# An f16 out projection in two parts, with the gate applied in the bank

## The diff under test

`wo_sb` and `heads_t` are replaced by f16 pairs (a high part and the rest). The weights are loaded once, scaled by a power of two from the sum of their squares, and split before the loop. ScalarE writes the high part of the turned heads, VectorE the rest. A product of the out projection becomes three f16 products. The gate and the scales are multiplied into the bank by VectorE before it adds the tile. GpSimd scales no weights. The column of ones beside the values is no longer scaled.

```diff
         wv_lo = sb("wv_lo", [PART, KT, H, N], F16)
-        wo_sb = sb("wo_sb", [PART, 2, NP // 2, D], F32)
+        wo_hi = sb("wo_hi", [PART, NP, D], F16)
+        wo_lo = sb("wo_lo", [PART, NP, D], F16)
         xin = sb("xin", [PART, NQ, D], F32)
...
         heads = sb("heads", [PART, NQ, 2 * N], F32)
-        heads_t = sb("heads_t", [PART, NP, P], F32)
+        heads_hi = sb("heads_hi", [PART, NP, P], F16)
+        heads_lo = sb("heads_lo", [PART, NP, P], F16)
 
         def view(tensor, first, n):
             return tensor[:].rearrange("p q k -> p (q k)")[:, 2 * first:2 * (first + n)].bitcast(F32)
 
         wmod_sb = view(p_lo, 0, KT * 6 * D).rearrange("p (t m) -> p t m", t=KT)
         wv_raw = view(p_lo, KT * 6 * D, KT * H * N).rearrange("p (t h n) -> p t h n", t=KT, h=H)
-        heads_flat = heads_t[:].rearrange("p t n -> p (t n)")
-        w16_all = heads_flat[:, 0:H * KT * 2 * N].bitcast(F16).rearrange("p (h s t m) -> p h s t m", h=H, s=2, t=KT)
-        wqk_raw = heads_flat[:, H * KT * 2 * N:2 * H * KT * 2 * N].rearrange("p (t h a n) -> p t h a n", t=KT, h=H, a=2)
+        w16_all = heads_hi[:].rearrange("p t n -> p (t n)").rearrange("p (h s t m) -> p h s t m", h=H, s=2, t=KT)
+        wqk_raw = heads_lo[:].rearrange("p t n -> p (t n)").bitcast(F32).rearrange("p (t h a n) -> p t h a n", t=KT, h=H, a=2)
+        wo_raw = view(p_hi, 4 * P, NP * D).rearrange("p (t d) -> p t d", t=NP)
         w_flat = p_hi[:].rearrange("p q k -> p (q k)")[:, 4 * P:8 * P]
...
 
-            def load_wo(b, a):
-                if b > 0:
-                    sp.wait_ge(ms_full, filled("O", b - 1, a, NQ - 1))
-                rows = w_o[a * (NP // 2) * PART:(a + 1) * (NP // 2) * PART, :]
-                sp.dma_start(wo_sb[:, a], rows.rearrange("(t p) d -> p t d", p=PART)).then_inc(wo_ld[a], 16)
-
             def load_gate(b):
                 if b > 0:
-                    sp.wait_ge(wo_ok[1], b)
+                    sp.wait_ge(x1_ok, b * NQ)
                 sp.dma_start(gate_bc[:], mods_dram[b, 0:D].partition_broadcast(PART)).then_inc(gate_ld, 16)
...
             load_x(0)
+            sp.dma_start(wo_raw, w_o.rearrange("(t p) d -> p t d", p=PART)).then_inc(wo_ld, 16)
             sp.wait_ge(mod_ok, 14)
...
                         store_x1(b - 1, 1)
-                    load_wo(b, 1)
                 if t == 13 and b > 0:
                     store_h2(b - 1, 1)
                 if t == 14:
                     load_x1(b, 1)
-                if t == 15 and b + 1 < B:
-                    load_gate(b + 1)
+                if t == 10 and b > 0:
+                    load_gate(b)
                 if g + 2 < G:
...
 
-            def scale_wo(b, a):
-                pool.wait_ge(wo_ld[a], 16 * (b + 1))
-                pool.wait_ge(gate_ld, 16 * (b + 1))
-                nc.gpsimd.tensor_tensor(wo_sb[:, a], wo_sb[:, a], gate_bc[:].unsqueeze(1).to_broadcast([PART, NP // 2, D]),
-                                        ALU.mult).then_inc(wo_ok[a], 1)
-
             def norm_row(b, q):
...
                             h2_shift_row(b - 1, q0 + j - 3)
-                if t == 8:
-                    scale_wo(b, 0)
-                if t == 14:
-                    scale_wo(b, 1)
             for p in range(4):
...
                                  accum_out=w_sum[:, 1:2]).then_inc(w_sum_ok, 1)
+            act.wait_ge(wo_ld, 16)
+            act.wait_ge(w_sum_ok, 2)
+            nc.scalar.activation(w_flat[:, 0:NP * D], wo_raw.rearrange("p t d -> p (t d)"), ACT.Square,
+                                 accum_out=w_sum[:, 2:3]).then_inc(w_sum_ok, 1)
 
...
                     act.wait_ge(w16_st, 16)
-                nc.scalar.activation(heads_t[:, pg % NP, half_cols(half)], ms_ps[:], ACT.Copy).then_inc(ms_free, 2)
+                nc.scalar.activation(heads_hi[:, pg % NP, half_cols(half)], ms_ps[:], ACT.Copy).then_inc(thi_ok, 1)
 
...
                     act.wait_ge(pv_mm, 4 * ((n - RP) // NQ + 1))
+                if n == NQ:
+                    act.wait_ge(wo_ok, 2)
                 act.wait_ge(exp_ok, n + 1)
...
             crow(0)
+            nc.scalar.activation(wo_hi[:], wo_raw, ACT.Copy, scale=scales[:, 3:4]).then_inc(wo_ok, 1)
             act.wait_ge(mods_st, 32)
...
 
+            n_turned = [0]
+
+            def heads_low(pg, half):
+                n_turned[0] += 1
+                dve.wait_ge(thi_ok, n_turned[0])
+                nc.vector.tensor_tensor(heads_lo[:, pg % NP, half_cols(half)], ms_ps[:], heads_hi[:, pg % NP, half_cols(half)],
+                                        ALU.subtract).then_inc(ms_free, 2)
+
+            def tail_heads_low(half):
+                dve.wait_ge(tail_turned, half + 1)
+                nc.vector.tensor_tensor(heads_lo[:, NP - 1, half_cols(half)], tail_turn(half), heads_hi[:, NP - 1, half_cols(half)],
+                                        ALU.subtract).then_inc(tail_low, 1)
+
+            n_gated = [0]
+
+            def gate(bank):
+                n_gated[0] += 1
+                nc.vector.scalar_tensor_tensor(out=bank[:, 0:D], in0=bank[:, 0:D], scalar=out_back[:, 0:1], in1=gate_bc[:],
+                                               op0=ALU.mult, op1=ALU.mult).then_inc(gated, 1)
+                dve.wait_ge(gated, n_gated[0])
+
             def add_out(b, a, q):
                 dve.wait_ge(ms_full, filled("O", b, a, q))
+                dve.wait_ge(gate_ld, 16 * (b + 1))
+                gate(ms_ps)
                 if a == 0:
...
                 dve.wait_ge(tail_mm, 2 + q + 1)
+                gate(tail_out(q))
                 nc.vector.tensor_tensor(x1_sb[:, q, :], tail_out(q)[:, 0:D], x1_sb[:, q, :], ALU.add).then_inc(x1_ok, 1)
...
             crow(0)
+            dve.wait_ge(wo_ok, 1)
+            nc.vector.scalar_tensor_tensor(out=wo_lo[:], in0=wo_raw, scalar=scales[:, 3:4], in1=wo_hi[:],
+                                           op0=ALU.mult, op1=ALU.subtract).then_inc(wo_ok, 1)
 
             for g in range(G):
                 b, t = divmod(g, H)
                 more = g + 1 < G
                 if more:
                     reduce_max(g + 1, 0)
+                if turned_early(g) is not None:
+                    heads_low(turned_early(g), 1)
                 if b + 1 < B:
...
                     reduce_max(g + 1, 5)
+                if turned_late(g) is not None:
+                    heads_low(turned_late(g), 0)
                 if g > 0:
...
                 collect(G - 1, p, tail_pv(p))
+            for half in range(2):
+                tail_heads_low(half)
             for q in range(QH + 2):
...
 
+            def out_product(bank, i, q, first, last):
+                nc.tensor.matmul(bank, heads_hi[:, i, tile_cols(q)], wo_hi[:, i, :], start=first, stop=False)
+                nc.tensor.matmul(bank, heads_hi[:, i, tile_cols(q)], wo_lo[:, i, :], start=False, stop=False)
+                return nc.tensor.matmul(bank, heads_lo[:, i, tile_cols(q)], wo_hi[:, i, :], start=False, stop=last)
+
             def project_out(b, a, q, part):
                 if part == 0:
-                    pe.wait_ge(wo_ok[a], b + 1)
+                    if b == 0 and a == 0 and q == 0:
+                        pe.wait_ge(wo_ok, 2)
                     free_for("O", b, a, q)
                 for i in range(part * (NP // 4), (part + 1) * (NP // 4)):
-                    mm = nc.tensor.matmul(ms_ps[:, 0:D], heads_t[:, a * (NP // 2) + i, tile_cols(q)], wo_sb[:, a, i, :],
-                                          start=(i == 0), stop=(i == NP // 2 - 1))
+                    mm = out_product(ms_ps[:, 0:D], a * (NP // 2) + i, q, i == 0, i == NP // 2 - 1)
                 if part == 1:
...
                 mm.then_inc(tail_mm, 1)
-            pe.wait_ge(wo_ok[1], B)
             pe.wait_ge(ms_free, 2 * len(fill_no))
-            pe.wait_ge(tail_turned, 2)
+            pe.wait_ge(tail_low, 2)
             for q in range(NQ):
                 if q >= 4:
                     pe.wait_ge(tail_added, q - 3)
                 first = 0 if q >= 6 else NP // 2
                 for i in range(first, NP):
-                    mm = nc.tensor.matmul(tail_out(q)[:, 0:D], heads_t[:, i, tile_cols(q)], wo_sb[:, i // (NP // 2), i % (NP // 2), :],
-                                          start=(i == first), stop=(i == NP - 1))
+                    mm = out_product(tail_out(q)[:, 0:D], i, q, i == first, i == NP - 1)
                 mm.then_inc(tail_mm, 1)
```

More of the change, by code:

```diff
@@ L185, in attention_phase @@
         top_w = sb("top_w", [PART, 1], F32)
[L186 to L189, removed]
+        w_sum = sb("w_sum", [PART, 3], F32)
+        bound = sb("bound", [PART, 4], F32)
+        scales = sb("scales", [PART, 4], F32)
+        inverse = sb("inverse", [PART, 4], F32)
+        out_back = sb("out_back", [PART, 1], F32)
         both = sb("both", [PART, 1], F32)
@@ L284, in attention_phase @@
         tail_turned = sem("tail_turned")
+        tail_low = sem("tail_low")
         tail_added = sem("tail_added")
```

(35 more changed lines are left out.)

## What the kernel has to compute

```python
ga = (2 * (ga >= 0) - 1) * jnp.maximum(jnp.abs(ga), 0.25)      # gb likewise
h = _layernorm(x, axis=-1) * (1 + ca) + sa
x = x + ga * attention(h, w_qkv, w_o)
h = _layernorm(x, axis=-1) * (1 + cb) + sb
x = x + gb * experts(h, router_w, router_b, w1, b1, w2, b2)
...
# attention
out = jnp.einsum('bhqk,bhkn->bhqn', softmax(q @ k.T / 8), v)
concat = out.transpose(0, 2, 1, 3).reshape(b, p, h * n)        # 1024 wide
return jnp.einsum('bpi,ij->bpj', concat, w_o)                  # w_o: 1024 x 256
```

## Baseline

| | before |
|---|---|
| time, median of 3 | 3573.43 us (3571.03 to 3577.32) |
| the profiled execution | 3570.21 us, its span 3568.4 us |
| granted TensorE clock, mean | 0.968 |
| busy TensorE / weight loads | 3283.5 us (92%) / 2158.0 us (60%) |
| busy VectorE | 2301.1 us (64%) |
| busy ScalarE | 2681.8 us (75%) |
| busy GpSimd | 2847.8 us (80%) |
| VectorE reduction of half a bank of maxima | 684 ns, 2048 times |
| VectorE add of a tile of the out projection | 424 ns |
| GpSimd scaling of half the out weights | 2358 ns, 16 times |

### Its profile

The page is one execution under the profiler, slowest core; times in us unless marked ns, Lnnn a source line. Parts: engine busy times, 40 slices in busy tenths (PEclk is TensorE's granted clock), DMA queues, the critical chain, the costliest instruction groups (busy, mean ns, idle before and its releaser), DMA issues. The chain is left out here.

```text
span 3568.4 us, 77239 instructions
## 1 busy us (share of the span) xinstructions
PE 3283.5 (92%) x30154; PEld 2158.0 (60%) x30155; DVE 2301.1 (64%) x4535; ACT 2681.8 (75%) x2939; POOL 2847.8 (80%) x2134
## 2 busy tenths in 40 slices
PE   4899999999999999999999999999999999971887
PEld 1456666666666666666666666666666666651665
DVE  4666666666766676666666676666666666647664
ACT  2788888887888888878887888888888888840553
POOL 1698888987899879988898889987998789940564
PEclk7999999999999999999999999999999999985998
DMA  4212221222122121222122212212221212112353
GB/s 104 61 41 54 49 61 46 57 54 55 47 49 61 50 63 45 63 50 63 45 61 54 53 46 53 57 50 63 49 60 50 53 47 62 50 51 36 98 125 66
DMA packets 244243, 205.48 MB, mean 58 GB/s; under 512 B 65952, under 2 KB 238504, under 8 KB 243888
## 3 DMA queue, kind: packets, MB, share of 16 engines
q1 hardware_dynamic: 236208, 187.94, 21.0%
q0 software_dynamic: 7680, 12.72, 1.8%
HBM read 75.96 MB, written 23.39 MB: 28 GB/s over the span
## 5 line engine op out<-in xcount | busy, mean ns | idle before, releaser
L536 POOL TENSOR_TENSOR p_lo<-prob,p_hi 128x1024 f16<-128x1024 f32 x1020 | 2167.2, 2133 | 410.0 <-ACT p_hi L685 402.4
L822 DVE TENSOR_REDUCE row_max<-max_ps 128x1 f32<-128x512 f32 x2048 | 1315.3, 684 | 410.0 <-PE max_ps L1146 355.6
L679 ACT ACTIVATE prob<-st_ps,exp_scale 128x1024 f32<-128x1024 f32 x1024 | 1134.1, 1108 | 253.7 <-PE st_ps L1168 250.7
L685 ACT ACTIVATE p_hi<-prob 128x1024 f16<-128x1024 f32 x1024 | 1082.9, 1057 | 138.9 <-PE pv_ps L1202 83.2
L1193 PE MATMUL pv_ps<-v_all,p_hi 128*128 128x129 f16 x8144 | 627.9, 220 | 5.5 <-DVE pv_inv L836 4.9
L1146 PE MATMUL max_ps<-k_hl,q_hh 128*128 128x512 f16 x2048 | 613.6, 380 | 19.0 <-DVE row_max L822 7.9
L1168 PE MATMUL st_ps<-q_lc,k_h 128*128 128x512 f16 x2048 | 612.9, 381 | 7.6 <-ACT q_lc L644 7.0
L1161 PE MATMUL st_ps<-q_hh,k_hl 128*128 128x512 f16 x2048 | 611.7, 380 | 0.0
L1193 PEld LDWEIGHTS pv_ps<-v_all,p_hi 128*128 128x128 f16 x8144 | 508.7, 98 | 110.3 <-DVE pv_inv L836 18.5
L1202 PE MATMUL pv_ps<-v_all,p_lo 128*128 128x65 f16 x8144 | 415.7, 193 | 7.8 <-POOL p_lo L536 7.1
L1168 PEld LDWEIGHTS st_ps<-q_lc,k_h 128*128 128x128 f16 x2048 | 199.7, 98 | 255.0 <-ACT q_lc L644 29.3
(11 more groups left out here) (258 smaller groups left out, 3347.4 us busy)
## 6 DMA issues: line engine op xcount, KB each, us to landing
q_hh<-qk_hi SPq DMA_DIRECT2D x512, 64.0 KB, 2.0
k_hl<-qk_hi SPq DMA_DIRECT2D x256, 64.0 KB, 1.9
k_h<-qk_hi SPq DMA_DIRECT2D x256, 64.0 KB, 2.0
k_hl<-qk_lo SPq DMA_DIRECT2D x256, 64.0 KB, 2.0
q_lc<-qk_lo SPq DMA_DIRECT2D x256, 64.0 KB, 2.0
w_sb<-in_L_ffn_w_dram SPq DMA_DIRECT2D x16, 1024.0 KB
w<-w_dram SPq DMA_DIRECT2D x126, 128.0 KB, 2.3
xin<-in_L_attn_inputs_dram SPq DMA_DIRECT2D x8, 1024.0 KB, 5.5
```

The lines of the kernel that those rows point to most:

```text
L536: nc.gpsimd.tensor_tensor(p_lo[:, n % RP, :], prob[:, n % RB, :], p_hi[:, n % RP, :], ALU.subtract).then_inc(plo_ok, 1)
L679: nc.scalar.activation(prob[:, n % RB, :], st_ps[n % 2][:], ACT.Exp, scale=exp_scale[:, 0:1]).then_inc(exp_ok, 1)
L685: nc.scalar.activation(p_hi[:, n % RP, :], prob[:, n % RB, :], ACT.Copy).then_inc(phi_ok, 1)
L822: nc.vector.tensor_reduce(row_max[:, i, h:h + 1], max_ps[:, half_cols(h)], AX.X, ALU.max).then_inc(max_red, 1)
```

## A guess before measuring

The prediction took TensorE, working in program order, to bound the attention phase. Its terms, -40 + 38 + 5 - 12 + 6 - 4, gave -7 us, with say 4 us more saved: 3562 us, range 3522 to 3602.

## On the chip

The kernel now needs 0.53% more time.

| | before | after |
|---|---|---|
| median of 5 runs | 3573.43 us | 3592.84 us (3591.68 to 3595.60) |
| ratio to before | | 1.0053 (95% interval 1.0039 to 1.0068) |
| span of the profiled execution | 3568.4 us | 3591.1 us |
| busy TensorE / VectorE | 3283.5 / 2301.1 us | 3234.1 / 2439.6 us |
| busy GpSimd | 2847.8 us | 2816.1 us |

The change makes the kernel 0.5% slower, about 19 us. TensorE is busy 49 us less, GpSimd 32 us less, and VectorE 139 us more.

What follows compares the result with a forecast made beforehand.

Steps and rivals of the forecast that it cites:

- the prediction's other terms: All but the projection's +38 us: second half -40, gate +5, GpSimd -12, start +6, tail -4, first half perhaps 4 more saved.
- The first half of each out tile: Out projection ahead of the row of maxima: 0.35 us saved becomes a longer wait there; perhaps 4 us survives.
- The second half: Out projection behind the row of maxima: 0.35 us saved in some 118 tiles comes through, about 40 us.
- The subtraction: VectorE's 0.68 us on the turned heads' bank, behind two reductions: odd projection 0.6 us later, 60 times, about 38 us lost.
- The gate: VectorE's multiplication in the out projection's bank: 0.43 us more bank time per tile, near its slack, costing 5 us.
- GpSimd's relief: GpSimd loses sixteen scalings of 2.36 us, so the turns' 12 us wait for its heads should go.
- The start and the tail: Before the loop, squares and parts of the weights cost some 6 us; the tail returns about 4 us.
- The strongest way to the other side: VectorE, 1.1 us more per head, delays odd projection over 1 us and negated maximum: about 3595 us; slower by over 0.2%: 0.36.

## Review

### Why the prediction was wrong

**The main cause.** The kernel became slower, 3573.4 to 3592.8 us, because of one operation: VectorE's subtraction that makes the low part of the turned heads. The turned heads are two finished heads that TensorE has transposed into a PSUM bank. The subtraction reads that bank after ScalarE's copy of the high part, and the bank is free only then. So in 55 odd heads the next projection (of queries and keys), a product into the same bank, starts 5.15 us after the row of maxima and not 4.36 us, as it did in 56 of them before. (The row of maxima is the small set of TensorE products that turns VectorE's negated maxima into a row; it stands between the two halves of each tile of the out projection.) With this operation alone added to the kernel before, it took 3611.7 us against 3569.1 us. With it alone taken out of the changed kernel, with as many products, it took 3560.1 us against 3573.4 us for the kernel before beside it. So all the rest of the change earned some 13 us, where the prediction's other terms come to 49 us, and the subtraction decides the sign.

**The first half of each out tile, forecast to be lost: right.** The prediction said that the 0.35 us that TensorE saves ahead of the row of maxima would turn into a longer wait for VectorE's negated maximum. The row starts 1.05 us after the tile's first product in both kernels, and now with a gap of 0.23 us ahead of it.

**The second half, forecast to bring 40 us: this step failed.** It took the 0.35 us that TensorE saves behind the row for time saved in the kernel, as if TensorE's own work alone set the time there. The next scores product needs the row that ScalarE copies, and that copy ends 1.72 to 1.73 us after the row starts in both kernels. The product moved from 1.93 to 1.79 us, so at most 0.14 us of 0.35 us came through, and only in even heads (0.08 to 0.14 us a head). In odd heads nothing came through, since ScalarE works without a gap until it has copied the turned heads, 3.71 us after the row before and after the change. With one product in place of three, TensorE worked about 100 us less and the kernel took 3585.2 us, at most 8 us less. The waits of the kernel before pointed to it: the weight loads of that scores product waited for ScalarE's copied row 95 times, 18 us in all.

```profile
PEld st_ps L1168 <- ACT q_lc L644: 18.1, 95, 1.1
```

**The subtraction, forecast to delay the odd projection by 0.6 us, 38 us in all: right in kind and near in total, too small for one head.** The bank is free 0.80 us later: 0.11 us until VectorE takes over from ScalarE, and 0.69 us of work. It did not stand behind VectorE's reductions, as forecast, but behind ScalarE's copy. Added to the kernel before it cost 42.6 us, taken out of the changed kernel it gave 33 us back. The prediction also counted the products' gain of 0.35 us in the same odd heads as income beside it, which was not there. The Trainium skill, "VectorE: DVE Perf Modes", section "The TRN2 errata", gives an f32 two-tensor operation of N columns (N + 151)/0.96 ns; at 512 columns that is 691 ns, and the trace agrees with 692 ns although one operand lies in PSUM and one is f16.

**The gate, forecast at 5 us: wrong, no cost shows.** VectorE's multiplication in the bank takes 0.49 us per tile, but VectorE is idle for 0.29 us ahead of the subtraction even with it, since it waits for ScalarE. Without the gate the ratio to before was 1.0067, with it 1.0053, and the intervals overlap.

**GpSimd's relief, forecast at 12 us on TensorE's waits for the heads that GpSimd scales: wrong.** GpSimd works 32 us less, but those waits are 13.3 us after and 12.3 us before. They fall in head 7 of a batch, and the scaling of weights came only after head 8 and after head 14. So it had no part in them.

**The start and the tail, +6 and -4 us.** The first row of maxima starts about 2 us later (at 101.5 us, before at 99.4 us). Among the kernels of the experiments that share this start it lay between 99.1 and 102.1 us, so the 2 us are not resolved. The part behind the last row is 4.6 us shorter, near the forecast, but in a scatter of 429.8 to 437.9 us over all kernels.

**The strongest way to the other side, 3595 us, met the time by luck, not by its mechanism.** It said that VectorE, with 1.1 us more work a head, comes late for the projection and for the negated maximum. It was on time for both: it was idle ahead of the subtraction, and it starts the negated maximum 0.82 us after the tile's first product, as before. With an operation of about the same length (683 ns, as often) that kept no bank occupied, the kernel took 3565.1 us, against 3560.1 us without it, a difference within the scatter of those runs (3555 to 3569 us).

The Trainium skill, "Perfetto Trace Analysis", section Optimization Strategies, advises to work on the engines that TensorE is waiting for. The trace agrees: 100 us less work on TensorE were worth at most 8 us, and some 86 us of VectorE's work cost 33 us where TensorE waited for it and nothing that the runs resolve where it did not.

### What to carry to other kernels

A busy TensorE is not proof that its time is worth anything where the change acts: look at the few steps around it, counted from one fixed event, and ask which engine's list has no gap. A bank that several engines read in turn is occupied for the sum of their reads, so a second reader put behind the first delays the next fill by its whole length, even with the reader's engine half idle. Two ways out were not tried here as whole kernels. The first reader could free the bank, where the low part can be made from something else. Or the second read could stand where the next fill comes later. In the even heads here the weight loads of the next fill waited 16.1 us in all for the subtraction, and TensorE's products had no gap for it.

### What the runs showed of the hardware that was not expected

A VectorE operation with two on-chip operands was stretched from 682 ns to a median of 1228 and up to 7854 ns while GpSimd ran operations that read on-chip tiles. Of the 126, the eight that met no operation of GpSimd took 682 to 693 ns. One lasted 4.83 us, through four operations of GpSimd that stood back to back:

```profile
2643.19 4.83 DVE L844 TENSOR_TENSOR heads_lo<-ident,heads_hi 128x512 f16<-128x512 f32 x1
```

With one operand in PSUM an operation of the same kind and size took 690 to 693 ns each time, and with a single on-chip operand (the statistics) 681 to 695 ns. The Trainium skill, "SBUF — State Buffer", section "Who interferes with whom", says that a VectorE instruction with two inputs in SBUF (the on-chip memory of these tiles) contends with a GpSimd instruction that reads SBUF, and one with a single such input does not. The trace agrees with both halves, by the durations above.

In the kernel without the subtraction more time was lost to the 1.2 GHz level of the clock than with it, in heads 7, 11 and 15. Ahead of one such fall TensorE had made the router's sixteen f32 products of 8 columns, in 1.95 us and after a gap of 0.35 us; the granted clock of the following 3 us was 0.61. An estimate from length times (1 - clock) of each head gives about 26 us lost to the clock there, against about 13 us with the subtraction. The Trainium skill, "TensorE: Matmul & The Clock Gate", Part 1, describes a gate with just these two levels that follows how busy TensorE has been lately. The trace agrees as far as it goes: stretches at 1.00 and mixtures down to 0.61 fit two levels. Why more was lost in the faster kernel, no run here tells.
